# An encoder layer with attention and routed FFN: one step handles two head pairs and two FFN units

## The chip, the cores and the metric

The kernel runs on one core of a Trainium2 chip. The metric is the device time of one execution in microseconds (us). The engines are TensorE (PE, with its weight loads as PEld), VectorE (DVE), ScalarE (ACT), GpSimd (POOL) and SyncE (SP); each works through its own instructions in a fixed order and waits on semaphores.

## What is computed

For 32 sequences of 256 tokens with 128 features (8192 tokens), in float32:

```
xn  = layernorm(x)                                   # no gain, no bias
q,k,v = xn Wq + bq, xn Wk + bk, xn Wv + bv            # 16 heads of 64
s   = q k^T / 8, masked above the diagonal
att = softmax(s + mask, axis=2) v                     # axis=2: over the QUERIES, for each key
y1  = concat(heads) Wc + bc
p   = softmax(xn gate_w^T);  two experts of 8 by top-2 of p + gate_b, weights p
ffn(e, t) = swiglu((t w1_e^T + b1_e) * (t w3_e^T + b3_e)) w2_e^T + b2_e
            # swiglu(h) = g sigmoid(1.702 g) (l + 1), g = min(h_even, 7), l = clip(h_odd, -7, 7)
out = x + y1 + sum over the two experts of p_e ffn(e, xn) + ffn(shared, xn)
```

The softmax divides each key's column of scores by that key's own sum. So the kernel keeps keys on the partitions, and divides V's rows by the sums instead of the probabilities.

## The kernel before

A sequence is eight **steps**, one per pair of heads, 256 steps in all, and the lists of all engines are written out by the same loop over sequence `b` and step `s` (`sequence` in each engine's block). Beside the pair each step may have one FFN **unit**, 128 tokens through one expert: steps 0 and 1 the shared expert on the sequence's own tokens, steps 2 to 7 routed tiles, six a sequence. Routed tiles exist only in sequences 7 to 30 (`FIRST_R`, `END_R`): 24 x 6 = 144 tiles of two halves of 72. `Unit` says which unit a step has, `n` and `r` number the units and the routed ones.

In step s TensorE does, in this order (`sequence`, TensorE's): scores of pair s; values of pair s - 1 (`values`); the transpose of the last unit's activation (`unit_turn`); the two products with w1 and w3 of this step's unit (`unit_in`, 128 x 512 into bank `p_h`); q and k of pair s + 2 (`project_qk`); in every second step V of two pairs (`project_v`, 256 columns for each of two token tiles); the out-projection of pair s - 2; the transpose of the next gathered tile (`turn_xu`); and the product with w2 of unit s - 2 with its bias (`unit_out`). q, k, V, and the unit's first products are made by `three`: both factors are split into two float32r parts, and three products of parts are added. Scores, values and the rest are plain float32.

Scores of a pair lie in two banks, one for each head, `p_s0` and `p_s1`: 256 columns of keys 0 to 127, and 128 of keys 128 to 255, for which earlier queries are masked anyway. The two heads of a pair take the two halves of the array's rows. VectorE adds the mask and takes the minimum over queries in one custom instruction (`mask_and_max`), ScalarE takes the exponential with the sum beside it (`exps`, `denom`), VectorE inverts and scales V (`invert_denom`, `scale_values`), and the values matmuls write heads 128 x 256 into bank `p_o`, whose other half takes the transposed gathered tile. ScalarE copies q and k with their bias (`qk_evac`), heads, the transposes, and `weigh` scales a routed output by the token's weight. VectorE adds V's bias (`bias_values`) and the bias of w1 and w3 (`unit_product`, from `b13`, spread over all partitions), multiplies the two products, and does the clips and the gate of the unit.

GpSimd normalises x (`normalise`), scatters the routing's slots, gathers each routed tile from `xn_dram` (`gather`) and adds results into `sum_dram` (`add_tile`, `add_seq`); all adds are chained on `added`, so one starts when the one before has landed. SyncE loads and stores.

In sequences 0 to 6 the kernel also transposes x in 16 groups of four tiles (`turn_xn`, `gate`), splits the experts' weights (`turn_w13`, `split_w13`), takes statistics (`statistics`), and routes each half of the tokens on VectorE in 52 chained operations (`subtract_max` to `place_second`), spread over the steps by `routing_stages`, between a step's masks and its reciprocal.

Of the kernel before, what the change touches and what calls it, by code (L numbers as in the profile page):

```python
# [6 lines left out]
ALU = mybir.AluOpType  # L29
# [10 lines left out]
STEPS = PAIRS  # L40
# [10 lines left out]
R_PER_SEQ = STEPS - 2  # L51


def is_int(v):
    return isinstance(v, int)

def units_before(b):  # L60

    if is_int(b) and b <= FIRST_R:
        return 2 * b
    if is_int(b) and b > END_R:
        return 2 * FIRST_R + STEPS * (END_R - FIRST_R) + 2 * (b - END_R)
    return STEPS * b - (STEPS - 2) * FIRST_R


def adds_before(b):


    if is_int(b):
        if b <= FIRST_R:
            return max(b - 1, 0)
        n = FIRST_R - 1 + 1 + 3
        if b <= END_R:
            return n + 7 * (b - FIRST_R - 1)
        n += 7 * (END_R - FIRST_R - 1) + 4
        return n + (b - END_R - 1)
    return 7 * b + (FIRST_R + 3 - 7 * (FIRST_R + 1))  # L80


def add_index_of_seq(b):

    late = 3 if not is_int(b) or FIRST_R <= b < END_R else 0
    return adds_before(b + 1) + late


def add_index_of_tile(b, j):

    if j >= 3:
        return adds_before(b + 1) + j - 3
    late = 0 if is_int(b) and b == FIRST_R else 3
    return adds_before(b) + late + 1 + j


class Unit:


    def __init__(self, b, s, end):  # L100
        if s < 0:
            b, s = b - 1, s + STEPS
        routing = not is_int(b) or FIRST_R <= b < END_R
        there = not is_int(b) or 0 <= b < end
        self.shared = there and s < 2
        self.routed = there and s >= 2 and routing
        self.there = self.shared or self.routed
        self.tt, self.j, self.b = s, s - 2, b
        self.q = s % 2
        if self.there:  # L110
            self.n = units_before(b) + s
        if self.routed:
            self.r = R_PER_SEQ * (b - FIRST_R) + self.j


def build(nc, source, Wq, bq, Wk, bk, Wv, bv, Wc, bc, gate_w, gate_b, w1, b1, w3, b3, w2, b2,
# [9 lines left out]
    assert RT * HALVES == R_PER_SEQ * (END_R - FIRST_R)  # L126
# [6 lines left out]
    SCATTERS = 4  # L133
    SCATTERS_LATE = 9
    SLOTS_AFTER = 8
    SCATTER_STEPS = -(-2 * HT // SCATTERS)
    STATS_FIRST = 3
    STATS_PARTS = [slice(0, 2 * GROUP * STATS_FIRST), slice(2 * GROUP * STATS_FIRST, TILES)]
    SMALL, CONSTS = 7, 7
    RT_CHOSEN, RT_COUNTED, RT_STEPS = 25, 37, 52  # L140
# [6 lines left out]
    bias_dram = nc.dram_tensor("bias_dram", (NE, 2, 2 * P), F32).ap()  # L147
# [4 lines left out]
    with ctx:  # L152
# [6 lines left out]
        def sem(name):  # L159
# [15 lines left out]
        b13 = sb("b13", [P, NE * 4 * P])  # L175
        b2r = sb("b2r", [P, NE * P], F32R)
        bv_bb = sb("bv_bb", [P, H * DK])
        bqk = sb("bqk", [P, 2, PAIRS])
# [5 lines left out]
        bias13 = sb("bias13", [2 * NE, 2 * P])  # L184
# [25 lines left out]
        end_cmp = raw[:, 3, 0:RT * E].rearrange("p (j e) -> p j e", e=E)  # L210
# [13 lines left out]
        probs = sb("probs", [P, 2, 2, SW])  # L224
        neg_max = sb("neg_max", [P, 2, 2, KT])
        denom = sb("denom", [P, 2, KT, 2])
        rdenom = sb("rdenom", [P, 2, KT, 2])
        vb = sb("vb", [P, KT, 2 * P])
        vs = sb("vs", [P, 2, KT, P])
        headsT = sb("headsT", [P, 2, L])  # L230

        slot = sb("slot", [P, R_PER_SEQ, 2], I32)
        xu = sb("xu", [P, 2, P])
        xuT = [sb(f"xuT{part}", [P, 2, P], F32R) for part in range(2)]
        hb = sb("hb", [P, 4 * P])
# [4 lines left out]
        tg = sb("tg", [P, 2, P])  # L240
        act_a = sb("act_a", [P, 2, P])
        aT = sb("aT", [P, 2, P])
        yu = sb("yu", [P, 2, P])

        p_qk, p_v, p_s0, p_s1, p_o, p_acc, p_h, p_t = [ps(n) for n in
            ("p_qk", "p_v", "p_s0", "p_s1", "p_o", "p_acc", "p_h", "p_t")]
        p_s = [p_s0, p_s1]


        zeroed = sem("zeroed")  # L250
# [1131 lines left out]
```

## Time and profile before

| | us |
|---|---|
| median of three runs | 1244.62 (1243.55 to 1245.52) |
| the profiled execution | 1244.43 |
| its span | 1242.7 |
| TensorE busy / weight loads busy | 1140.0 / 957.1 |
| VectorE busy | 1004.4 |
| ScalarE busy | 926.4 |
| GpSimd busy | 631.5 |

Busy times are sums over the span in which the engine had at least one instruction under way; they overlap each other. Matmuls are pipelined and their ends are modelled, so what a matmul costs is read from the distance between starts, not from its length. A float32 matmul leaves two records. In lines of a profile, `L957` is line 957 of the kernel before; an arrow `<-` in brackets names what ended the idle time ahead of an instruction.

### The profile page before, as it was taken

Reading aid. Unit: us, or ns where it says so; the run is one execution under the profiler, and the core shown is the slowest. Engines: PE = TensorE matmul, PEld = TensorE weight load, DVE = VectorE, ACT = ScalarE, POOL = GpSimd, SP = SyncE. Lnnn points to the kernel's source line nnn. Section 1 sums busy time; section 2 is a strip of 40 time slices with the busy share of each in tenths; the row PEclk is TensorE's granted clock in tenths of the full one; section 3 lists DMA queues with packets and bytes.
Section 4 is the critical chain, followed back from the end, with each engine's and each line's share of the span. In section 5 each row is a group of like instructions: output and inputs, shape, how many; then the busy total and the mean of one; then the engine's idle time right before and its main releaser. Section 6 shows DMA issues by size and latency. Waiting matters only on the chain.

```text
span 1242.7 us, 33213 instructions
## 1 busy us (share of the span) xinstructions
PE 1140.0 (92%) x9202; PEld 957.1 (77%) x9202; DVE 1004.4 (81%) x4430; ACT 926.4 (75%) x3571; POOL 631.5 (51%) x669
## 2 busy tenths in 40 slices
PE   1889798899999999999999999999999999999996
PEld 1778676677888888888888888888888888888884
DVE  5777977866888888888888888888888888888883
ACT  2777576577777877777877777877777877877875
POOL 1334287775577765445444454454454544454531
PEclk9999899899999999999999999999999999999999
DMA  9786431001122222222222222322222212222213
GB/s 218 208 261 203 112 99 36 15 18 19 29 35 28 31 36 38 33 36 29 35 35 36 34 35 27 99 37 36 33 36 27 37 31 34 34 37 27 35 20 79
DMA packets 93855, 71.13 MB, mean 57 GB/s; under 512 B 19959, under 2 KB 86974, under 8 KB 93406
## 3 DMA queue, kind: packets, MB, share of 16 engines
q0 software_dynamic: 38208, 23.38, 15.2%
q1 hardware_dynamic: 47150, 41.45, 11.3%
q10 hardware_dynamic: 8320, 4.19, 1.3%
q8 instruction: 81, 1.33, 0.4%
q14 instruction: 96, 0.79, 0.2%
HBM read 42.33 MB, written 35.03 MB: 62 GB/s over the span
## 4 chain that ended last, share of the span: by engine, by line
PE 70%; DVE 13%; issue 7%; ACT 5%; SPq 2%; POOL 1%; DMA 1%; DVEq 1%; POOLq 0%; ACTq 0%
PE p_s L930 13%; PE p_o L957 13%; PE p_acc L967 7%; PE p_qk L794 4%; PE p_qk L796 4%; PE p_qk L795 4%; PE p_t L891 4%; ACT probs L711 4%; PE p_h L794 3%; PE p_h L795 3%; PE p_h L796 3%; DVE masked_s L1234 3%; PE p_t L904 3%; PE p_v L796 2%; PE p_v L794 2%
## 5 line engine op out<-in xcount | busy, mean ns | idle before, releaser
L711 ACT ACTIVATE probs<-masked_s,neg_max 128x256 f32<-128x256 f32 (+1 forms) x1024 | 455.5, 447 | 169.4 <-DVE neg_max L1234 163.2
L1234 DVE CUSTOM_DVE_ANT_0 masked_s<-p_s,mask 128x256 f32<-128x256 f32 (+1 forms) x1024 | 305.4, 353 | 46.9 <-PE p_s L930 45.8
L621 POOL DMA_INDIRECT sum_dram<-yu,slot x144 | 229.1, 1591 | 203.0 <-ACT yu L740 160.6
L957 PE MATMUL p_o<-probs,vs 128*64 128x256 f32 (+1 forms) x2048 | 225.6, 340 | 55.1 <-DVE vs L1256 35.6
L606 POOL DMA_INDIRECT xu<-xn_dram,slot x144 | 150.0, 1042 | 223.7 <-PE p_o L859 122.8
L930 PE MATMUL p_s<-qk 64*128 64x256 f32 (+1 forms) x2048 | 237.6, 351 | 0.1
L957 PEld LDWEIGHTS p_o<-probs,vs 128*64 128x64 f32 x2048 | 132.0, 137 | 126.8 <-DVE vs L1256 78.1
L700 ACT ACTIVATE qk<-p_qk,bqk 128x256 f32<-128x256 f32 x512 | 212.8, 471 | 5.1 <-DMA bv_bb<-in_L_attn_bv 3.7
L930 PEld LDWEIGHTS p_s<-qk 64*128 64x128 f32 x2048 | 177.0, 186 | 34.7 <-issue 3.4
L1270 DVE TENSOR_TENSOR hb<-p_h,b 128x512 f32<-128x512 f32 x208 | 143.3, 689 | 68.7 <-PE p_h L796 68.3
L711 ACT ACTIVATION_READ_ACCUMULATOR probs<-masked_s,neg_max 128x1 f32 x1024 | 194.1, 190 | 0.0
L967 PE MATMUL p_acc<-wc,headsT 128*128 128x128 f32 x1024 | 157.1, 276 | 2.5 <-DVE yout L1297 1.6
L794 PE MATMUL p_qk<-xT,wqkv 128*128 128x256 f32 x512 | 150.4, 294 | 3.7 <-DVE xT L1353 2.0
L587 POOL DMA_INDIRECT slots_dram<-pairs,slot_row x128 | 126.1, 985 | 39.7 <-issue 37.8
L796 PE MATMUL p_qk<-xT,wqkv 128*128 128x256 f32 x512 | 144.9, 283 | 0.0
L795 PE MATMUL p_qk<-xT,wqkv 128*128 128x256 f32 x512 | 144.0, 281 | 0.0
L967 PEld LDWEIGHTS p_acc<-wc,headsT 128*128 128x128 f32 x1024 | 136.6, 192 | 4.3 <-issue 3.0
L728 ACT ACTIVATE th<-gmin 128x128 f32<-128x128 f32 x208 | 64.4, 309 | 91.7 <-DVE gmin L1276 91.7
L794 PEld LDWEIGHTS p_qk<-xT,wqkv 128*128 128x128 f32 x512 | 97.6, 191 | 20.0 <-issue 7.9
L1256 DVE TENSOR_TENSOR vs<-vb,rdenom 128x256 f32<-128x256 f32 x256 | 107.4, 420 | 2.3 <-DVE rdenom L1249 0.3
L795 PEld LDWEIGHTS p_qk<-xT,wqkv 128*128 128x128 f32 x512 | 97.6, 191 | 8.8
L391 POOL TENSOR_SCALAR xg<-xg,moments,rstd 128x128 f32<-128x128 f32 x60 | 50.0, 867 | 103.1 <-DMA xg<-in_L_attn_source 88.5
(154 smaller groups left out, 2378.7 us busy)
## 6 DMA issues: line engine op xcount, KB each, us to landing
xnT_dram<-xnT SPq DMA_DIRECT2D x32, 256.0 KB, 3.0
xT<-xnT_dram SPq DMA_DIRECT2D x30, 256.0 KB
xg<-in_L_attn_source SPq DMA_DIRECT2D x16, 256.0 KB, 3.8
xs<-in_L_attn_source ACTq DMA_DIRECT2D x8, 512.0 KB, 6.0
xn_dram<-xg SPq DMA_DIRECT2D x16, 256.0 KB, 3.9
sum_dram<-yout POOLq DMA_DIRECT2D x32, 128.0 KB
xu<-xn_dram,slot POOLq DMA_INDIRECT x144, 2.6
sum_dram<-yu,slot POOLq DMA_INDIRECT x144
```

The source lines that it names most:

```text
L606: pool.indirect_dma_start(out=xu[:, u.j % 2, :], out_offset=None, in_=xn_dram[:, :], in_offset=bass.IndirectOffsetOnAxis(ap=slot[:, u.j, 0 ...
L621: pool.indirect_dma_start(out=sum_dram[:, :], out_offset=bass.IndirectOffsetOnAxis(ap=slot[:, u.j, 0:1].bitcast(U32), axis=0), in_=yu[:, u ...
L700: ins = act.activation(qk[:, p % 2, j, :], p_qk[:, j * L:(j + 1) * L], ACT.Identity, bias=bqk[:, j, p:p + 1])
L711: ins = act.activation(probs[:, p % 2, hh, cols], masked_s[:, p % 2, hh, cols], ACT.Exp, bias=neg_max[:, p % 2, hh, kt:kt + 1], scale=-1.0 ...
L794: pe.matmul(dst, stat[0], mov[0], start=start, stop=False, **kw)
L795: pe.matmul(dst, stat[1], mov[0], start=False, stop=False, **kw)
L796: return pe.matmul(dst, stat[0], mov[1], start=False, stop=stop, **kw)
L930: ins = pe.matmul(p_s[hh][:, QOFF[kt]:QOFF[kt] + QCOLS[kt]], qk[rows, p % 2, 1, kt * P:(kt + 1) * P], qk[rows, p % 2, 0, kt * P:L], start= ...
L957: ins = pe.matmul(p_o[rows, kt * P:L], vs[:, p % 2, kt, rows], probs[:, p % 2, hh, QOFF[kt]:QOFF[kt] + QCOLS[kt]], start=(kt == 0), stop=( ...
L967: ins = pe.matmul(p_acc[:, tt * P:(tt + 1) * P], headsT[:, p % 2, tt * P:(tt + 1) * P], wc[:, p, :], start=(p == 0 and tt == 0), stop=Fals ...
L1234: ins = dve.tensor_tensor_reduce(out=masked_s[:, p % 2, hh, cols], in0=p_s[hh][:, cols], in1=mask[:, 0:QCOLS[kt]], scale=-SCALE, scalar=-M ...
L1270: dve.tensor_tensor(hb[:, :], p_h[:, :], b13[:, at], ALU.add).then_inc(h_biased, 1)
```

## The change

A step (`dstep(k)`, k = 4 b + d) now handles two pairs, x = 0 and 1, and the two units of a **duo**: d = 0 the shared expert on both token tiles, d = 1 to 3 two routed tiles. There are 128 such steps. Stages are as late as before, but counted in these steps: values of k - 1, out-projection of k - 2.

- **Scores.** Three banks: `p_sa` and `p_sb` hold the first keys of both pairs for head 0 and head 1, `p_sk` all second keys. Masks and exponentials go in four parts of two.
- **Values, heads.** The values of both pairs fill `p_o` (512 columns), one copy takes them. V of both pairs is scaled straight from `p_v`; `vb` is gone.
- **Shared banks.** `p_qk` takes q and k of pair 0 of the next step and later the units' outputs; `p_v` takes q and k of pair 1 and later V. `p_o` takes both transposes after heads are copied. `p_t` is gone; x's groups and the gate use `p_h`.
- **Biases.** Normalised features add up to zero, so feature 127 is minus the sum of the others. Its row of the weights is subtracted from the others', feature 127 is set to 1, and its row of weights becomes the bias. For q, k, v that is done with a `pivot` matrix on TensorE, for w1 and w3 by GpSimd on the raw tiles (`fix_w13`). `b13`, `bv_bb`, `bqk` and their loads are gone.
- **Units.** ScalarE copies the w3 half of `p_h` (`copy_h3`), VectorE multiplies it with the w1 half in PSUM. Clips, tanh, gate, transposed copies and the split of the gathered tile are one instruction for both units.
- **Order.** Placement of groups, weights and routing is by tables; VectorE does statistics and routing at the end of its step. GpSimd reads slots directly, without a copy into `slot`.

The core of the diff (declarations, semaphores and the parts that only change their counts are left out):

```diff
+        group_turns = (0, 1, 2, 4, 5, 6, 8, 9, 10, 14, 16, 17, 18, 20, 21)
+        w13_turns = (2, 3, 6, 7, 10, 11, 14, 15)
+        max_at, first_at, second_at = (9, 22), (10, 23), (11, 24)
+        count_at, place_at, place_second_at = (12, 25), (13, 26), (14, 27)
...
             eng.wait_ge(xg_in[g % 2], 16 * (g // 2 + 1))
+            eng.memset(xg[:, g % 2, :, ROW:P], 1.0)
...
+            def fix_w13(e):
...
+                pool.tensor_tensor(w[:, :, :, 0:ROW], w[:, :, :, 0:ROW], w[:, :, :, ROW:P].to_broadcast([P, 2, 2, ROW]),
+                                   ALU.subtract).then_inc(raw_13_less, 1)
+                pool.wait_ge(raw_13_less, n + 1)
+                pool.tensor_copy(w[:, :, :, ROW], b13T[:, :, :, e]).then_inc(raw_13_fixed, 1)
...
-            for j, bias in enumerate((bq, bk)):
-                sp.dma_start(bqk[:, j, :], bias.rearrange("(c u) k -> (u k) c", u=2), allow_slow_non_contiguous=True).then_inc(small_in, 16)
-            sp.dma_start(bv_bb[:, :], bv.rearrange("h k -> (h k)").rearrange("(a n) -> a n", a=1).to_broadcast([P, H * DK])).then_inc(small_in, 16)
...
+            for i in range(3):
+                pe.wait_ge(raw_qkv_in[i], 16)
+                if i == 2:
+                    pe.wait_ge(qkv_lo, 1)
+                for k, bank in enumerate(qkv_banks[i]):
+                    ins = pe.matmul(bank[:, :], pivot[:, :], raw[:, i, 512 * k:512 * (k + 1)], start=True, stop=True)
+                ins.then_inc(qkv_turned, 1)
...
+                pe.wait_ge(qk_ready, 2 * k + 2)
+                if k >= 1:
+                    pe.wait_ge(masked, 4 * k)
+                first_keys(0, 0)
+                second_keys(0, 1)
+                second_keys(1, 1).then_inc(scores_second, 1)
+                first_keys(1, 0).then_inc(scores_first[0], 1)
+                first_keys(0, 1)
+                pe.wait_ge(scores_second, 2 * k + 1)
+                second_keys(0, 0)
+                first_keys(1, 1).then_inc(scores_first[1], 1)
+                second_keys(1, 0).then_inc(scores_second, 1)
```

TensorE's step:

```diff
+                scores(k)
+                if u.there:
+                    unit_in(u, 0, k)
+                project_qk(k + 1, 0)
+                values(k - 1)
+                project_qk(k + 1, 1)
+                if u.there:
+                    unit_in(u, 1, k)
+                if group_at(k - 1) is not None:
+                    gate(group_at(k - 1))
+                out_projection(k - 2)
...
+                    unit_turn(duo(k - 1))
+                if duo(k + 1).routed:
+                    turn_xu(duo(k + 1))
...
+                project_v(k)
+                if duo(k - 2).there:
+                    unit_out(duo(k - 2), k)
+                if group_at(k) is not None:
+                    turn_xn(group_at(k), k)
```

ScalarE's step:

```diff
+                if duo(k - 3).routed:
+                    weigh(duo(k - 3))
+                qk_evac(k + 1, 0)
...
+                    copy_h3(u, 0)
+                exps(k, 0)
+                heads_evac(k - 1)
+                qk_evac(k + 1, 1)
...
+                exps(k, 1)
+                if u.there:
+                    copy_h3(u, 1)
+                if duo(k + 1).routed:
+                    split_xu(duo(k + 1))
+                exps(k, 2)
+                exps(k, 3)
+                if duo(k - 1).there:
+                    evac_aT(duo(k - 1), duo(k + 1))
...
+                    tanh(u)
```

VectorE's step, with statistics, the sums of logits and the stages of the routing at its end:

```diff
+                mask_and_max(k, 0)
+                mask_and_max(k, 1)
...
+                    unit_product(u, 0)
+                mask_and_max(k, 2)
+                mask_and_max(k, 3)
+                if u.there:
+                    unit_product(u, 1)
+                    unit_clip_linear(u)
+                if duo(k + 1).routed:
+                    split_xu(duo(k + 1))
+                if u.there:
+                    unit_clip(u)
+                invert_denom(k)
+                scale_values(k)
...
+                    unit_gate(u)
...
+                    unit_linear(u)
...
+                    ins = statistics(g)
```

GpSimd's step, after `normalise` and `fix_w13`:

```diff
+                for i in range(2):
+                    if duo(k + 2).routed:
+                        gather(duo(k + 2), i)
+                    if duo(k - 3).routed:
+                        add_tile(duo(k - 3), i)
+                if k % DS == 2 and k > DS:
+                    add_seq(k // DS - 1)
+                for h in range(HALVES):
+                    scatter_slots(h, k)
```

The waits that decide in the walk through a step: `project_qk(k + 1, 0)` waits for `yu_ready` of the duo of k - 3, `project_v(k)` for the second copy of q and k, `unit_in(u, 1, k)` for the first product, and `unit_product(u, i)` for `copy_h3(u, i)`.

## Rows read from the trace of the kernel before

**Rows 1.** One line's own view, the copies of `yout` in the middle
```profile
L1297 DVE TENSOR_TENSOR yout<-p_acc,out_bias x25: 419/420/422, 314.6 to 1211.5; 128x256 f32<-128x256 f32 x25
```

**Rows 2.** Three stretches: us, busy us (x instructions) by engine, clock, DMA
```profile
34.60:314.60 280.00, 247.58 (x2001) 204.77 (x2001) 214.85 (x954) 192.45 (x710) 155.53 (x168) 0.96 0.37 106
314.60:1211.50 896.90, 866.05 (x7010) 731.28 (x7010) 761.53 (x3336) 709.89 (x2784) 466.61 (x480) 1.00 0.23 35
1211.50:1242.70 31.20, 19.23 (x159) 14.88 (x157) 12.14 (x59) 15.87 (x64) 3.25 (x3) 0.91 0.30 79
```

**Rows 3.** Who waited for whom, TensorE, 300 to 1200 us: us, times, longest
```profile
PE p_o L957 <- issue: 18.6, 50, 0.4
PE p_o L957 <- DVE vs L1256: 12.8, 24, 0.8
```

**Rows 4.** Timeline, 700 to 710 us: start, us, engine, line
```profile
700.80 0.28 DVE L1263 TENSOR_TENSOR xuT<-p_o,xuT 128x128 fp32r<-128x128 f32 x1
...
701.18 0.87 PE L957 MATMUL p_o<-probs,vs 128*64 128x256 f32 x8 [0.40 <-issue]
...
702.82 0.26 ACT L732 ACTIVATE aT<-p_t 128x128 f32<-128x128 f32 x1
...
702.98 0.37 ACT L720 ACTIVATE headsT<-p_o 128x256 f32<-128x256 f32 x1
...
703.24 0.51 ACT L711 ACTIVATE probs<-masked_s,neg_max 128x256 f32<-128x256 f32 x1
...
705.20 0.92 PE L930 MATMUL p_s<-qk 64*128 64x256 f32 x8
...
706.05 0.87 PE L957 MATMUL p_o<-probs,vs 128*64 128x256 f32 x8
...
706.85 0.33 PE L891 MATMUL p_t<-ident,act_a 128*128 128x128 f32 x1
...
707.72 0.28 PE L794 MATMUL p_qk<-xT,wqkv 128*128 128x256 f32 x1
...
708.42 0.61 PE L967 MATMUL p_acc<-wc,headsT 128*128 128x128 f32 x4
...
709.35 0.92 PE L930 MATMUL p_s<-qk 64*128 64x256 f32 x8
```

**Rows 5.** Groups by line and form: busy us, mean ns, idle before
```profile
L711 ACT ACTIVATE probs<-masked_s,neg_max 128x256 f32<-128x256 f32 (+1 forms) x1024 | 455.5, 447 | 169.4 <-DVE neg_max L1234 163.2
L700 ACT ACTIVATE qk<-p_qk,bqk 128x256 f32<-128x256 f32 x512 | 212.8, 471 | 5.1 <-DMA bv_bb<-in_L_attn_bv 3.7
L1270 DVE TENSOR_TENSOR hb<-p_h,b 128x512 f32<-128x512 f32 x208 | 143.3, 689 | 68.7 <-PE p_h L796 68.3
L391 POOL TENSOR_SCALAR xg<-xg,moments,rstd 128x128 f32<-128x128 f32 x60 | 50.0, 867 | 103.1 <-DMA xg<-in_L_attn_source 88.5
L695 ACT ACTIVATE xnT<-p_t 128x512 fp32r<-128x512 f32 x16 | 9.5, 595 | 12.9 <-PE p_t L831 12.9
L740 ACT ACTIVATE yu<-p_t,slot 128x128 f32<-128x128 f32 x144 | 51.9, 360 | 4.2 <-PE p_t L905 2.5 <-DMA sum_dram<-yu,slot 0.6
```

**Rows 6.** Timeline of GpSimd around four adds into `sum_dram`
```profile
409.79 1.59 POOL L621 DMA_INDIRECT sum_dram<-yu,slot  x1 [1.40 <-DMA sum_dram<-yu,slot]
...
413.84 1.58 POOL L621 DMA_INDIRECT sum_dram<-yu,slot  x1 [1.18 <-DMA sum_dram<-yu,slot]
...
725.76 1.59 POOL L621 DMA_INDIRECT sum_dram<-yu,slot  x1 [0.30 <-issue]
...
731.30 1.31 POOL L628 DMA_DIRECT2D sum_dram<-yout  x1 [1.82 <-DMA sum_dram<-yu,slot]
```

**Rows 7.** Timeline of the start, SyncE's queue and ScalarE
```profile
18.75 5.37 SPq L430 DMA_DIRECT2D bqk<-in_L_attn_bk  x1
...
31.98 0.84 ACT L700 ACTIVATE qk<-p_qk,bqk 128x256 f32<-128x256 f32 x2 [3.73 <-DMA bv_bb<-in_L_attn_bv]
```

**Rows 8.** Groups by form, the routing chain's first
```profile
L1151 DVE TENSOR_TENSOR scratch<-scratch,first_key 128x256 f32<-128x256 f32 x4 | 1.7, 430 | 0.1
```

More of the change, by code:

```diff
@@ L39 @@
 PAIRS = H // 2
-STEPS = PAIRS
+DS = 4
 E = 8
@@ L83, in add_index_of_seq @@
[L83 to L106, printed above, removed]
+D_PER_SEQ = DS - 1
@@ L174, in build @@
         gateT = sb("gateT", [P, 2, E], F32R)
[L175 removed]
+        pivot = sb("pivot", [P, P])
+        b13T = sb("b13T", [P, 2, 2, NE])
+        qkv_bias = [sb(f"qkv_bias{k}", [3, H * DK], F32R if k else F32) for k in range(3)]
         b2r = sb("b2r", [P, NE * P], F32R)
[L177 to L178 removed]
         gate_bb = sb("gate_bb", [P, E])
@@ L654, in _ @@
+            for k in range(LAST + 3):
+                dstep(k)
         @block.scalar
@@ new lines, in qk_evac, with exps @@
+            def qk_evac(k, x):
+                if k >= LAST:
+                    return
+                bank = (p_qk, p_v)[x]
+                if k >= 1:
+                    act.wait_ge(scores_first[1], k)
+                    act.wait_ge(scores_second, 2 * k)
+                act.wait_ge(qk_proj, 2 * k + x + 1)
+                act.activation(qk[:, x, :, :].rearrange("p j l -> p (j l)"), bank[:, :], ACT.Copy).then_inc(qk_ready, 1)
+            def exps(k, part):
+                if k >= LAST:
+                    return
+                if part == 0 and k >= 2:
+                    act.wait_ge(av_done, k - 1)
+                    act.wait_ge(rdenom_done, k - 1)
+                act.wait_ge(masked, 4 * k + part + 1)
+                for x, hh, kt in score_parts[part]:
@@ L785, in _ @@
             qk_evac(0, 0)
-            main_loop(act, sequence)
-            heads_evac(B - 1, PAIRS - 1)
+            qk_evac(0, 1)
+            for k in range(LAST + 1):
+                dstep(k)
         @block.tensor
@@ new lines, in project_v @@
+            def project_v(k):
+                if k >= LAST:
+                    return
+                b, d = divmod(k, DS)
+                if k + 1 < LAST:
+                    pe.wait_ge(qk_ready, 2 * (k + 1) + 2)
+                else:
+                    pe.wait_ge(v_scaled, k)
+                cols = slice(d * 2 * P, (d + 1) * 2 * P)
+                for kt in range(KT):
+                    dst = p_v[:, kt * 2 * P:(kt + 1) * 2 * P]
+                    ins = three(dst, [xT[b % 2][:, part, kt * P:(kt + 1) * P] for part in range(2)],
+                                [w[:, 2, cols] for w in wqkv], start=True, stop=True)
+                ins.then_inc(v_proj, 1)
@@ new lines, in values @@
+            def values(k):
+                if not 0 <= k < LAST:
+                    return
+                pe.wait_ge(v_scaled, k + 1)
+                if duo(k - 1).there:
+                    pe.wait_ge(aT_ready, duo(k - 1).n + 1)
+                if duo(k + 1).routed:
+                    pe.wait_ge(xuT_lo, duo(k + 1).r + 1)
+                if k in w13_turns:
+                    pe.wait_ge(wT_lo, w13_before(k + 1))
+                if k in w2_turns:
+                    pe.wait_ge(w2T_ready, w2_before(k + 1))
+                for x in range(2):
+                    for kt in range(KT):
+                        for hh in range(2):
+                            rows = slice(DK * hh, DK * (hh + 1))
+                            ins = pe.matmul(p_o[rows, x * L + kt * P:(x + 1) * L], vs[:, k % 2, kt, x * P + DK * hh:x * P + DK * (hh + 1)],
+                                            probs[:, k % 2, x, hh, QOFF[kt]:QOFF[kt] + QCOLS[kt]],
+                                            start=(kt == 0), stop=(kt == KT - 1), skip_group_check=True)
+                ins.then_inc(av_done, 1)
@@ L1044, in _ @@
-            values(B - 1, PAIRS - 1, None)
-            out_projection(B - 1, PAIRS - 1)
+            for k in range(LAST + 2):
+                dstep(k)
         @block.vector
```

1021 lines of the change are left out of this document (466 added, 555 removed).

## The prediction

> **What bounds the kernel now.** I read the busy times first: TensorE is busy for 1140 of 1242.7 us, the others far less. Then I cut the span at the copies of the attention output, `yout`, one per sequence. Its 25 copies from 314.6 to 1211.5 us enclose 24 sequences, so one sequence of eight steps with routed units takes 37.37 us [rows 1]. In that stretch TensorE is busy 866.05 of 896.9 us at a granted clock of 1.00: 30.9 us idle, 1.29 us a sequence [rows 2]. So the middle is TensorE's, to 3.4%. From 34.6 to 314.6 us it idles 32.4 us of 280, and there VectorE is busy 214.85 us [rows 2].
>
> The waits of TensorE between 300 and 1200 us are one wait, ahead of the value matmuls (L957) [rows 3]. The profile names `vs`, or nobody. The timeline shows another: the value matmuls of 701.18 start right after VectorE has ended its part of `xuT` (L1263, 700.80 + 0.28), which `values` awaits because both lie in bank `p_o`. In the next step nothing waits: scores start at 705.20, values at 706.05 [rows 4].
>
> **TensorE's own work.** From the starts in [rows 4] a step is: scores 0.85, values 0.80, turn and unit product 0.87, projections of q and k 0.70, then 0.93 for out-projection, turning the gathered tile and unit output (708.42 to 709.35). Every second step adds V's projection, six matmuls like the projection's six, 0.70. Two steps: 2 x 4.15 + 0.70 = 9.0 us. The other way round, 37.37 - 1.29 = 36.08 us a sequence is 9.02 us for two steps, so the pieces are complete.
>
> The change keeps every one of these matmuls and merges two steps. Scores: in 0.85 us run 256 + 256 + 128 + 128 columns, half of them on each half of the rows. If the halves run side by side, streaming needs 384 columns; the projections show 0.70 / 6 = 0.117 us for 256 columns in one pass, and float32 then takes four (the values' 0.80 for as many columns allows no more), so 384 x 4 x 0.117 / 256 = 0.70 us, leaving about 0.15 us of entry and exit. The new order pairs one 256 on the one half with two 128s on the other. If each half goes on by itself, eight matmuls cost 2 x 0.70 + 0.15 = 1.55, that is 0.15 less than 1.70; with the exit hidden better, 0.2 less. Values keep their pairing, 1.60 becomes 1.45. The turns of two units stand together: about 0.1 less. I take 0.4 us less per duo, 8.6 to 8.7 us. Bounds: 0.6 less, and 0.3 more if unequal partners wait for each other (a rival below).
>
> The bias of V, of q and k and of w1/w3 costs TensorE nothing in the loop, since the 128th feature was multiplied anyway.
>
> **VectorE per two steps.** Removed: `vb` and two `hb`, all three 512 wide, 0.689 each [rows 5], 2.07 us. The product now reads PSUM and a copy, in the same 256 elements. Scaling V, the clips, the gate and the splits are done once at double width, so their fixed parts fall: about 1 us more. VectorE was at 761.53 of 896.9 us [rows 2], 7.9 us of 9.34; it falls to about 5. It is no bound in the middle.
>
> **ScalarE per two steps.** Removed: four `qk` copies (0.471 each), two of heads, of `xuT`, of `aT`. Added: two `qk` copies of 512, one of 512 for heads, two `h3` copies of 256. A 512 copy lasts 0.595 [rows 5]. Back to back a copy of 128 takes 702.98 - 702.82 = 0.16 us and one of 256 takes 703.24 - 702.98 = 0.26 [rows 4]; 512 is then 0.50 by the same slope. Exponentials stay: eight of 0.447 on average (L711) [rows 5], 3.6 us. Sum: `weigh` 2 x 0.36 at most, `qk` 1.0, `h3` 0.52, exps 3.6, heads 0.50, `xuT` 0.26, `aT` 0.26, tanh 0.35: 7.2 us, against 7.4 before (709.89 of 896.9). It fits into 8.7, but ScalarE takes its work in one fixed order and now closes a ring: `weigh` frees bank `p_qk`, TensorE projects into it (0.70 plus about 0.3 until its end is seen), ScalarE copies it. Ring: 7.2 + 1.0 + 0.2 of semaphores = 8.4 us. That is 0.3 below TensorE's 8.7. The second ring, from values over the second projection (0.70), its copy, exps 1 to 3 (2.6), reciprocal and scaling (0.9) back to the next values, is 1.45 + 0.70 + 0.3 + 0.5 + 2.6 + 0.3 + 0.9 + 0.3 = 7.1. The new wait on `scores_second` in the middle of the scores is for a matmul three places earlier: hidden. The wait for `xuT` ahead of the values is gone, since it is now for the unit that TensorE has already used in this step; nothing else is late there, `vs` is ready 1 us early. I keep 0.7 us a sequence for jitter where 1.29 stood.
>
> Middle: 36.08 - 4 x 0.4 = 34.5, plus 0.7 = 35.2 us a sequence, 2.2 less, x 24 = **52 us gained**.
>
> **GpSimd.** `slot` copies go (144). Adds into `sum_dram` are chained: each waits for the one before. Their spacing when the DMA released the next was 413.84 - 409.79 = 4.05 us and at worst 731.30 - 725.76 = 5.54 [rows 6]. Seven adds a sequence: 28 to 39 us, at 4.4 it is 31, under 35.2. Two now fall into one step of 8.7 (8.8 at 4.4), but every fourth step has none of a tile, and `yu` has room for two duos. Counted at nothing; its cover is 4 us a sequence.
>
> **Before the routed part.** There 21 of 28 duos have no unit. TensorE's share is 2 x (0.85 + 0.80 + 0.70) + 0.88 + 0.70, less the merging, 6.0 us; but the order scores, masks, exps, scaling, and only then the next masks gives a ring: masks 0.7, four groups of exps 3.6, heads and `qk` copies between them 1.0, semaphores 0.3, reciprocal and scaling 0.9 = 6.5, say 6.8 us. Seven duos with a shared unit take 7.8. That is 143 + 55 = 198 us. What VectorE does at the end of a step comes on top, since the next masks stand behind it: statistics, 8 groups of operations less the first three, 5 x 2.1; splitting w1/w3, 8 x 1; routing, twice 52 chained operations of 0.43 at most ([rows 8] is the first of 33 kinds), some 19 us each, of which about 0.7 a step is hidden, so 35 us for both; turning 15 groups 5 us. GpSimd has 64 scatters, normalising at 0.867 a tile [rows 5] and now eight repairs of a weight tile: I put a stall of 5 us. 198 + 10 + 8 + 35 + 5 + 5 = 261 us. Before, routing ran while ScalarE did the exponentials, and the same stretch took 280 - 10 (the `yout` of sequence 6 is copied in the third step of sequence 7) = 270. Gain 9; bounds 25 gained, 10 lost. I take **10**.
>
> **Start.** SyncE issues q's and k's bias columns for some 6 us (L430, 5.37 for one), and ScalarE's first copy waited until 31.98 for `bv_bb` [rows 7]. Both go: up to 5 us. In their place three bias rows are loaded ahead of the weights (about 1), six pivot matmuls of 512 columns, which by the projection's pace and four passes are 0.94 each (1.9 if TensorE is at the lower of its two levels there), and the repair of the shared w1/w3 on GpSimd after it has landed: 512 elements, between 0.7 (VectorE's time for as many, L1270) and 3.5 us (4 x 0.867, L391), then the gate's. TensorE's transposes, `xT` and the first projection follow it. And the first step needs two pairs. -4 to +6; I take **2 lost**.
>
> **End.** After 1211.5 us TensorE is busy for 19.23 of 31.2 us [rows 2]: these steps without units are held by masks, exps and scaling as well, once a pair instead of once a duo. I take 2 gained of the 12 idle, bounds 0 and 4; the last two pairs drain through the same chain as before.
>
> Sum: 1242.7 + 2 - 10 - 52 - 2 = 1180.7; the profiled execution took 1244.43, 1.7 more than its span, and stands 0.2 below the median. **1182 us**.
>
> **Rivals.**
> *Unequal partners wait.* Each pair of scores matmuls, one on each half of the rows, ends together. The trace shows only equal pairs, so it does not exclude it. Then the eight cost four slots of 256 columns, 4 x 0.47 = 1.87 plus 0.15, 2.0 instead of 1.5: about 0.45 a duo for some 100 duos that are TensorE's, 40 to 45 us lost: 1225.
> The Trainium skill, "TensorE: Matmul & The Clock Gate", "Part 3: Packing small matmuls — row/col tiling", says that only weight loads are pulled ahead, while matmuls begin and end in program order ("pc-monotone in start AND end"). By that rule a 128 behind a 256 can't end first, and 1225 would be the sum, not 1182; no trace here has a pair of unequal length.
> *The add chain binds.* Contended by gathers, an add takes 5.2 instead of 4.4: 7 x 5.2 = 36.4 a sequence, 1210. For it: 5.54 was seen; against: 4.05 too, with the smaller distances when nothing queued between.
> *Slower: ScalarE's ring.* Take each copy at its full length rather than back to back, because each now waits for something fresh: `weigh` 0.72, `qk` 1.19, `h3` 0.74, exps 3.6, heads 0.6, the rest 1.2, projection and its end 1.1, four waits of 0.2, and the wait for the gathered tile's turn, which stands behind the out-projection, 0.6: 9.75 us a duo. From 9.34 on it costs; at 9.75 1.6 us a sequence, 39 in all, with no gain elsewhere but 10: 1242.7 + 39 + 2 - 12 + 1.7 = 1273. Against: ScalarE had 187 us of idle time in the middle.
> *More than forecast.* No idle left, 0.6 less a duo: 33.7 a sequence, 1147.
>
> **How the numbers follow.** Forecast 0.55 (1165 to 1205), unequal partners 0.20, add chain 0.08, ScalarE's ring 0.10, more 0.07. The range 1148 to 1230 leaves out the ring and half of the last. A difference under 0.2% can't be told from none; faster by more 0.88, within 0.02, slower 0.10.
>
> **What would show it.** Right: `yout` copies 35.2 us apart; no wait ahead of L957's counterpart; eight scores matmuls in 1.5 to 1.6 us; VectorE near 5 of 8.7. Wrong: scores at 2.0; TensorE idle ahead of the first projection for ScalarE's `yu` or `qk`; GpSimd's adds released only by the DMA; the start of the loop past 40 us.

## The result, and the profile after

The changed kernel takes 1238.31 us (median of 11 runs, 1232.27 to 1241.34), the kernel before beside it 1243.55 (1241.94 to 1246.47): a ratio of 0.9946, interval 0.9928 to 0.9963. It is 5 us (0.5%) faster, where 62 were forecast, and outside the range. The profiled execution, 1241.34 us with a span of 1239.3, is the slowest of the eleven, 3 us above the median.

The page of the kernel after, busy time by engine and three rows of the span in 40 slices:

```profile
PE 1133.6 (91%) x9216; PEld 975.3 (79%) x9216; DVE 740.2 (60%) x3358; ACT 865.9 (70%) x3118; POOL 586.3 (47%) x562
...
PE   3777987998799998999989999999999999999996
...
POOL 2110313657245666566666555445444445444432
PEclk9788898998899999999999999999999999999998
```

A slice is 31 us. TensorE idles in the first eleven slices (341 us), at a lower granted clock, and a little in two later ones, near 480 and 635 us. The windows of the kernel after, with columns as in [rows 2]: the steps before the routed part, 266.1 us of the middle in which sequences are late, and the rest of the middle.

```profile
33.00:334.00 301.00, 244.61 (x1901) 208.44 (x1901) 168.28 (x777) 167.64 (x593) 109.33 (x158) 0.90 0.30 85
...
459.10:725.20 266.10, 248.13 (x2046) 213.01 (x2045) 156.34 (x701) 194.82 (x707) 163.22 (x137) 1.00 0.23 34
725.20:1179.50 454.30, 454.30 (x3798) 395.71 (x3797) 288.49 (x1301) 361.84 (x1313) 221.20 (x171) 1.00 0.25 40
```

The last is the middle as the change meant it: TensorE has no idle time. Its 13 sequences take 454.3 / 13 = 34.95 us each, against 37.37 [rows 1] and 35.2 forecast. VectorE is busy for 288.49 / 52 = 5.5 us of a duo's 8.74 there (about 5 were forecast) and ScalarE for 361.84 / 52 = 7.0 (7.2). The copies of `yout`, which answer to [rows 1]:

```profile
L1271 DVE TENSOR_TENSOR yout<-p_acc,out_bias x25: 415/417/419, 354.9 to 1212.6; 128x256 f32<-128x256 f32 x25
```

But the first of them comes at 354.9 instead of 314.6, and seven of the sequences, those from 459.1 to 725.2 us, take 36.0 to 39.5 us: 266.1 - 7 x 34.95 = 21.5 us too many. The sum by stages, in us of each profiled execution (the routed part begins with the scores of duo-step 28; before, with the step that does the same pair, at about 304.6):

| stage | before | forecast | after | three moves (below) |
|---|---|---|---|---|
| start to first scores | 34.6 | 36.6 | 33.0 | 32.9 |
| to the routed part | 270 | 260 | 301.1 | 244.9 |
| from there to the end | 938 | 884 | 905.2 | 881.9 |
| span | 1242.7 | 1180.7 | 1239.3 | 1159.7 |

**The early stage.** TensorE's waits from 33 to 334 us (us in total, times, longest):

```profile
PE p_h L794 <- issue: 23.9, 9, 4.8
PE p_h L748 <- DVE hgl L1244: 7.7, 3, 4.6
PE p_v L748 <- ACT qk L642: 6.8, 2, 5.4
PE p_o L756 <- ACT headsT L665: 5.3, 1, 5.3
PE p_h L748 <- DVE logits L1201: 4.2, 3, 3.0
```

L794 is the turn of the next four token tiles, L1201 the sum of the gate's logits. Gate and turn share bank `p_h`, so the turn waits for the sum. That is not new: before, both used `p_t`, with the same wait. New is how close they stand. Timelines of the kernel before, gate, sum and next turn:

```profile
107.65 0.26 PE L840 MATMUL p_t<-gateT,xnT 128*128 128x16 f32 x1
...
109.76 0.22 DVE L1223 TENSOR_REDUCE logits<-p_t 128x32 f32<-128x64 f32 x1
...
112.67 0.60 PE L831 MATMUL p_t<-ident,xg 128*128 128x128 f32 x4
```

Gate and next turn belonged to different steps, with scores and values between them, and the sum had ended 2.7 us ahead of the turn. Now both stand in one merged step (`gate(group_at(k - 1))`, then `turn_xn(group_at(k), k)` at its end), and the sum between them is at the end of VectorE's step. What `p_h` adds is that a unit's first product waits for the sum too, the 4.2 us above. The profile names nobody for 23.9 us; the timeline of VectorE, then of TensorE, shows it, in a step whose gate began at 102.87:

```profile
109.22 0.20 DVE L1224 RECIPROCAL rdenom<-denom 128x8 f32<-128x8 f32 x1 [5.57 <-ACT probs L654]
...
110.40 0.39 DVE L1068 RECIPROCAL rstd<-rstd 128x40 f32<-128x40 f32 x1
110.83 0.22 DVE L1201 TENSOR_REDUCE logits<-p_h 128x32 f32<-128x64 f32 x1
```

```profile
106.69 0.41 PE L750 MATMUL p_v<-wqkv,xT 128*128 128x256 f32 x1
111.15 1.09 PE L794 MATMUL p_h<-ident,xg 128*128 128x128 f32 x4 [4.05 <-issue]
112.17 0.79 PE L847 MATMUL p_sa<-qk 64*128 64x256 f32 x1
```

VectorE stands for 5.57 us in front of the reciprocal, until the last exponential, and does the 0.22 us sum behind it, though its input was there. TensorE's turn needs that sum, and the next scores stand behind the turn. Of the 5.57 us, 2.8 are a square root on ScalarE with two table loads (1.28 + 0.24 + 1.28), which this step alone has; the turn of 58.26 waited 4.84 us without them. The step takes 16.0 us here, and 11.7 with the sum moved (e1, below). Three windows; the third figure from the end is the granted clock:

```profile
105.00:107.00 2.00, 2.00 (x10) 1.81 (x9) 0.00 (x0) 1.96 (x4) 0.00 (x0) 0.50 1.85 573
108.00:111.00 3.00, 0.00 (x0) 0.00 (x0) 1.71 (x5) 1.46 (x8) 0.15 (x2) 1.00 0.00 0
111.10:113.50 2.40, 2.35 (x12) 2.05 (x14) 0.00 (x0) 0.00 (x0) 2.40 (x5) 0.50 0.04 11
```

After 4.05 us without work the turn and the scores behind it run at 0.50, the lower of TensorE's two levels (1.2 of 2.4 GHz). But the level was 0.50 already for V's projection at 105 to 107 us, which came behind an idle stretch of 1.86 us (until 102.87) and the small matmuls of the gate, and 1.00 was granted while TensorE idled. So these rows don't put the lower clock down to one wait.

**The scatters.** From 400 to 1150 us TensorE waited for one thing only, apart from 3.6 us:

```profile
PE p_o L956 <- DMA xu<-xn_dram,slots: 14.3, 11, 1.8
```

That is the gathered tile. GpSimd's timeline between two adds, in the same sequence:

```profile
516.05 1.29 POOL L564 DMA_DIRECT2D sum_dram<-yout  x1 [2.61 <-DMA sum_dram<-yu,slots]
...
521.59 0.99 POOL L534 DMA_INDIRECT slots_dram<-pairs,slot_row  x1 [0.30 <-issue]
...
526.71 1.06 POOL L534 DMA_INDIRECT slots_dram<-pairs,slot_row  x1 [0.30 <-issue]
528.07 0.98 POOL L545 DMA_INDIRECT xu<-xn_dram,slots  x1 [0.30 <-issue]
529.35 1.64 POOL L558 DMA_INDIRECT sum_dram<-yu,slots  x1 [0.30 <-issue]
```

Five scatters stand together (1.28 us each, 6.5 us from 521.59 to 528.07), and the next gather and the next add of the chain stand behind them. Ahead of them came three adds (507.81, 511.88, 516.05), each of which waited for the one before. `scatters_at` puts 0, 1, 1 and 5 into the four steps of a sequence.

The scatters run from 346.2 to 695.3 us, yet the first three sequences with them, to 459.1, are not late. A lead is used up first. The second gather of the pair behind the block of five, in these three sequences:

```profile
373.12 1.00 POOL L545 DMA_INDIRECT xu<-xn_dram,slots  x1 [0.30 <-issue]
...
412.36 0.99 POOL L545 DMA_INDIRECT xu<-xn_dram,slots  x1 [0.30 <-issue]
...
451.41 0.99 POOL L545 DMA_INDIRECT xu<-xn_dram,slots  x1 [0.30 <-issue]
```

They are 39.2 and 39.1 us apart, while TensorE's sequence takes 34.95. TensorE turns these tiles at 385.62, 420.57 and 455.51, so 12.5, 8.2 and 4.1 us later; then it waits. Between 459.1 and 725.2 us it idles for 18.0 us, of the 21.5 lost; in the other 3.5 it counts as busy, and why is open.

### The profile page after: what moved, and what is told of

Its sections match the earlier page's. It is cut to its first block, busy times and chain, and to the rows that moved or that the text cites. A ratio compares the mean times of both kernels' runs of the same rounds, so it can differ in the third digit from the quotient of the medians.

```text
span 1239.3 us, 29206 instructions
## 1 busy us (share of the span) xinstructions
PE 1133.6 (91%) x9216; PEld 975.3 (79%) x9216; DVE 740.2 (60%) x3358; ACT 865.9 (70%) x3118; POOL 586.3 (47%) x562
## 4 chain that ended last, share of the span: by engine, by line
PE 58%; DMA 13%; issue 8%; ACT 7%; POOL 7%; DVE 6%; SPq 1%; POOLq 0%; ACTq 0%; DVEq 0%
DMA sum_dram<-yu,slots 11%; PE p_o L902 9%; PE p_sa L847 6%; PE p_acc L916 6%; ACT probs L654 4%; PE p_v L748 4%; PE p_h L748 4%; POOL slots_dram L534 3%; PE p_v L750 3%; PE p_sk L852 3%; PE p_v L749 3%; PE p_h L750 3%; PE p_h L749 3%; PE p_qk L748 2%; PE p_sb L847 2%
## 5 line engine op out<-in xcount | busy, mean ns | idle before, releaser
L558 POOL DMA_INDIRECT sum_dram<-yu,slots x144 | 231.0, 1604 | 277.7 <-DMA sum_dram<-yu,slots 142.9
L852 PE MATMUL p_sk<-qk 64*128 64x128 f32 x1024 | 176.2, 294 | 0.0
L545 POOL DMA_INDIRECT xu<-xn_dram,slots x144 | 143.2, 995 | 60.4 <-issue 39.9
L847 PE MATMUL p_sa<-qk 64*128 64x256 f32 x512 | 152.0, 419 | 3.6 <-issue 3.6
L852 PEld LDWEIGHTS p_sk<-qk 64*128 64x128 f32 x1024 | 149.6, 196 | 5.9
L847 PE MATMUL p_sb<-qk 64*128 64x256 f32 x512 | 137.9, 391 | 0.0
L1215 DVE CUSTOM_DVE_ANT_0 masked_s<-p_sk,mask 128x128 f32<-128x128 f32 x512 | 117.2, 285 | 0.0
L1215 DVE CUSTOM_DVE_ANT_0 masked_s<-p_sa,mask 128x256 f32<-128x256 f32 x256 | 97.6, 419 | 22.1 <-PE p_sa L847 21.9
L847 PEld LDWEIGHTS p_sa<-qk 64*128 64x128 f32 x512 | 90.0, 195 | 18.0 <-issue 9.3
L1215 DVE CUSTOM_DVE_ANT_0 masked_s<-p_sb,mask 128x256 f32<-128x256 f32 x256 | 97.8, 420 | 0.4
```

Source lines behind the costliest of these rows:

```text
L545: pool.indirect_dma_start(out=xu[:, u.r % 2, i, :], out_offset=None, in_=xn_dram[:, :], in_offset=bass.IndirectOffsetOnAxis(ap=slots[:, t, ...
L558: pool.indirect_dma_start(out=sum_dram[:, :], out_offset=bass.IndirectOffsetOnAxis(ap=slots[:, 2 * u.r + i, 0:1].bitcast(U32), axis=0), in ...
L847: return pe.matmul(p_s[hh][:, x * L:(x + 1) * L], qk[rows, x, 1, 0:P], qk[rows, x, 0, :], start=True, stop=True, skip_group_check=True)
L852: return pe.matmul(p_sk[:, (2 * hh + x) * P:(2 * hh + x + 1) * P], qk[rows, x, 1, P:L], qk[rows, x, 0, P:L], start=True, stop=True, skip_g ...
L1215: ins = dve.tensor_tensor_reduce(out=masked_s[:, x, hh, cols], in0=scores, in1=mask[:, 0:QCOLS[kt]], scale=-SCALE, scalar=-MASKED, op0=ALU ...
```

## The experiments

**Three moves: the sum, the scatters, the routing.** Each alone on the changed kernel, then together. Edits are shortened here and below, and two stand side by side.

```diff
 # e1: VectorE's step                      # e2: GpSimd's step
+    sum_logits(group_at(k - 1))           -    return (0, 1, 1, 5)[k % DS]
     split_xu; unit_clip                   +    return (2, 2, 3, 0)[k % DS]
     invert_denom(k)                            add_tile(duo(k - 3), i)
...                                        +    scatter_slots(1, k, i, i + 1)
-    sum_logits(group_at(k - 1))
```

e3 moves `statistics`, `gate_softmax`, `choose_first` to `place_second` ahead of `invert_denom(k)`.

> Only the place of the logits' sum in VectorE's step moves: from its end (behind statistics and the weight split) to right behind the last mask. Theory A (the shared bank p_h holds TensorE up: the turn of the next token group waits for that sum, 28.7 us of waits in the trace after, and the low granted clock of steps 0 to 27 follows from the idle time): those waits go almost wholly, the 28 steps after the first scores take 270 to 280 us instead of 301, and the time is 1210 to 1220. Theory B (the ring masks, exponentials, reciprocal, scaling, next masks sets these steps and the turn waits only because it comes last): the wait moves to the next scores or the next projection, and the time stays within 5 us of 1238.

Measured 1203.03 us (1201.31 to 1205.41), 0.9675 of the kernel before (0.9657 to 0.9693): 35 us less than the changed kernel, more than theory A said. (Differences of stages below are between profiled executions, differences of times between medians.) The early stage falls from 301.1 to 266.9 us and the waits at L794 for the sum are gone, of which 5.3 us come back as waits of the gate (L802, 4.0 before, 9.3 now); theory B falls. Behind the early stage another 5.3 us are gone (899.9 instead of 905.2): the seven late sequences lose 16.2 us instead of 21.5. The window of the early stage:

```profile
33.00:299.40 266.40, 231.84 (x1899) 199.35 (x1895) 169.21 (x776) 167.93 (x595) 109.52 (x158) 0.94 0.34 97
```

Between the two windows 22 us are idle time (56.4 to 34.6), and 13 are the same 1900 matmuls done in 231.8 us instead of 244.6, at a granted clock of 0.94 instead of 0.90.

> Only the places of the second half's 64 scatters change: one behind each of the seven adds of a sequence, instead of 0, 1, 1 and 5 in its four steps. Theory A (GpSimd's order: the block of five, 6.4 us, stands ahead of the next gathers, and these come late by as much): sequences 11 to 18 take 35.0 us instead of 36.0 to 39.5, and the time falls by 18 to 24 us, to 1215 to 1220. Theory B (the scatters' transfers themselves slow the adds and gathers in the DMA queue, wherever they stand): these sequences stay at 38 us or more, some of it later, and the time stays at 1235 to 1240.

Measured 1214.87 us (1211.27 to 1219.41), 0.977 (0.9738 to 0.9803). From the first `yout` of the 25 on all sequences but the first and the last take 34.9 to 35.0 us. Eight of them, the seven that were late and the one ahead of these, take 279.6 / 8 = 34.95:

```profile
418.50:698.10 279.60, 279.60 (x2338) 243.56 (x2337) 178.63 (x802) 222.57 (x808) 181.58 (x151) 1.00 0.24 36
```

As many scatters as before go through the same queue, and none costs anything: it was their place. Theory A. The early stage, which this edit leaves as it was, took 296.0 us instead of 301.1; so much can differ between two executions of the same code.

> Only VectorE's order changes: statistics and the chained operations of the routing stand ahead of the reciprocal of the denominators, so under ScalarE's exponentials, instead of at the end of the step. The logits' sum stays at the end. Theory A (they are in the ring of the step, since the next masks stand behind them): the routing steps (11 to 15 us now) fall to 9 to 11, the statistics steps 0 to 4 lose about 1.5 us each, and the time falls by 15 to 25 us, to 1213 to 1223. Theory B (only the chain's length counts, wherever it stands, since values wait for the scaling behind it): at most 5 us gained.

Measured 1208.67 us (1206.36 to 1214.25), 0.9729 (0.9701 to 0.9757): 30 us less. The early stage takes 278.2 us, 22.9 less; another 12.4 us lie behind it (892.8 instead of 905.2), where only six sequences are late, by 12.2 us together instead of 21.5, and the first step of the routed part takes 8.0 us instead of 10.0; why fewer are late is open. The sum's waits stay (18.5 us at L794), so this is a cause of its own.

> The three moves together. If each acts on a wait of its own, the gains add but for some 10 us that the first and the third share: 50 to 65 us below 1238, that is 1175 to 1190, with the early stretch near the 261 us and the sequences near the 35.2 us that were forecast. If the early stretch is bound by a thing that none of them touches (TensorE's low granted clock by itself, or GpSimd's normalising and first scatters), it stays above 285 us and the time above 1200.

Measured 1162.64 us (1160.05 to 1163.54), 0.9342 of the kernel before (0.9323 to 0.9361), 76 us below the changed kernel. The early stage loses 56.2 us, where e1 and e3 alone lose 34.2 and 22.9: they add, to within the 5 us by which executions differ. The three gains in time, 35, 23 and 30 us, do not add: e1 and e3 had also shortened the late sequences, by 5.3 and 9.3 us, and e2 removes that loss for all. Its two windows, early and middle:

```profile
33.00:278.00 245.00, 224.12 (x1902) 192.68 (x1904) 170.35 (x784) 167.60 (x592) 108.93 (x157) 0.97 0.37 105
...
296.60:1132.80 836.20, 835.93 (x6995) 728.27 (x6994) 532.10 (x2395) 665.66 (x2419) 455.13 (x362) 1.00 0.24 37
```

The early idle time is 20.9 us, and the middle has 0.3 us of it in 836. From the routed part on the kernel is TensorE's; before it, 8.5% of the stage is still idle.

**What a group of matmuls on half the array costs.** On the kernel with the three moves, the joining that the change did is undone in two places.

```diff
 # e5                              # e6
     project_qk(k + 1, 0)              first_keys(0,0) second_keys(0,1)
-    values(k - 1)                     first_keys(0,1) second_keys(0,0)
+    values(k - 1, 0)              +   unit_in(duo(k), 0, k)
     project_qk(k + 1, 1)              second_keys(1,0) first_keys(1,1)
+    values(k - 1, 1)                  first_keys(1,0) second_keys(1,1)
```

> On the kernel with the three moves (1162.6 us): the values of a duo are two groups of eight again, one ahead of the second projection of q and k, one behind it. Theory A (each group of matmuls on half the columns pays about 0.15 us of entry and exit, so that joining two saves 0.15 a duo): 96 duos that are TensorE's wholly and some 30 that are so partly give 15 to 19 us, 1178 to 1182. Theory B (the middle got faster because its waits went, 1.29 us a sequence before, not by joining groups): within 3 us of 1162.6.

Measured 1205.49 us (1203.14 to 1210.9), 0.9697 (0.9665 to 0.9729): 43 us more, above both. A sequence takes 36.3 us, 0.34 a duo, with TensorE busy all of 700 us. The timeline has the rest:

```profile
868.02 0.29 PE L751 MATMUL p_qk<-xT,wqkv 128*128 128x256 f32 x1
868.24 0.87 PE L903 MATMUL p_o<-probs,vs 128*64 128x256 f32 x8
869.04 0.39 PE L749 MATMUL p_v<-xT,wqkv 128*128 128x256 f32 x1
869.26 0.28 PE L750 MATMUL p_v<-xT,wqkv 128*128 128x256 f32 x1
869.38 0.28 PE L751 MATMUL p_v<-xT,wqkv 128*128 128x256 f32 x1
```

Two groups last 2 x 0.80 = 1.60 us and one lasts 1.45: 0.15. But the last full matmul before a group takes 868.24 - 868.02 = 0.22 us until the group starts, and the first behind it 869.26 - 869.04 = 0.22, where its neighbours take 0.12. Each border costs 0.10 outside the group too: 0.15 + 0.10 + 0.10 = 0.35. The Trainium skill, "TensorEngine Tiling (Array Packing)", "Key Properties", says that a change of the tiling mode drains the engine; the trace agrees, and this is its price here.

> On the same kernel: the eight scores of a duo are two groups of four, one a pair, with the first gate and linear product of the unit between them. Theory A (two groups last 2 x 0.85 as before, one lasts 1.51): 0.19 a duo, 18 to 24 us, 1181 to 1187. Theory B (the width in columns alone counts): within 3 us of 1162.6. If the first masks, which now come later, hold up the exponentials, it is more than either.

Measured 1250.93 us (1249.0 to 1254.77), 1.0061 (1.0038 to 1.0084): 88 us more, four times theory A. A sequence takes 38.2 us, 0.81 a duo, again without idle time on TensorE. The weight loads show a part of it:

```profile
867.56 0.29 PEld L853 LDWEIGHTS p_sk<-qk 64*128 64x128 f32 x2 [0.25 <-PE p_sk L853]
```

In a group of four, the wait that keeps both halves out of one bank at the same time is in front of the last matmul, with one matmul between it and the one that it waits for: that group lasts 1.19 us (866.79 to 867.98). In the second group two lie between, and it lasts 0.96. Together 2.15 against 1.51 for the eight is 0.64, and with the two borders of a visit at 0.1 each that makes 0.84 of the 0.81 measured. Against groups of 0.85, as in [rows 4], the order within my groups of four makes 0.34 + 0.11 = 0.45 of it, over half: the run does not measure what the joining saved.

**ScalarE's ring.**

```diff
+    act.activation(raw[:, 2, ...], bank[:, :], ACT.Copy)   # x == 0, k >= 28
     act.activation(qk[:, x], bank[:, :], ACT.Copy)
```

> On the same kernel: ScalarE copies each first bank of q and k twice from step 28 on (100 further copies of 128x512, 0.5 to 0.6 us each), the spare copy ahead of the one that is waited for. It lengthens the ring of weighing, projection, copy and exponentials. Theory A (as forecast, the ring takes 8.4 us of the 8.74 of a step): 0.2 to 0.3 us a step, 20 to 30 us, 1183 to 1193. Theory B (the ring has the room that ScalarE's idle time of 1.8 us a step suggests): within 3 us of 1162.6.

Measured 1163.2 us (1161.8 to 1163.93), 0.9344 (0.9327 to 0.9362), against 1162.64: nothing. The 100 copies are in the trace at 599 ns each, and the sequences stay at 34.9. Each moves the copy that TensorE's next scores need by 0.50 us (867.33 to 867.83), and TensorE still has no wait from 400 to 1100 us. So the ring that the prediction put at 8.4 us, 0.3 below a step's 8.74, has at least 0.5 us of room.

> On the same kernel: the statistics of step 0 go back to the step's end, since their data come late there and the first scaling stands behind them (step 0 takes 11.7 us with them ahead, 9.5 in the kernel in which only the sum was moved). Theory A: 2 us less, 1160.5. Theory B (step 0 waits for something else, the later steps take it back): within 0.5 us of 1162.6.

Measured 1162.49 us (1158.86 to 1166.26), 0.933 (0.9301 to 0.9359): no difference that can be told. Step 0 takes 11.8 us with the statistics at its end, 11.7 in e4 and 9.5 in e5 with them ahead, so they are not what sets it.

**One visit for scores and values.** If a border is dear, scores and values should stand side by side again, as they did before the change.

```diff
 # e9, TensorE                     # e10, as well
     scores(k)                     +   exps(k, 0); copy_h3(u, 0); exps(k, 1)
+    values(k - 1)                     qk_evac(k + 1, 0)
     unit_in(u, 0, k)              -   exps(k, 0) ... exps(k, 1)
     project_qk(k + 1, 0)              mask_and_max(k, 0)
-    values(k - 1)                 +   unit_gate, unit_linear of duo(k - 1)
```

> On the kernel with the three moves: TensorE does the values of the duo before right behind the scores, and the unit's first product and both projections of q and k after them. The two kinds of matmul on half the array then stand in one visit. Each visit costs, by the values apart (1.35 us a sequence for four further visits), 0.34 us. Theory A (a visit less saves 0.3 a duo and nothing is late): 35 us less, about 1128. Theory B (the ring of values, projection, copy, exponentials, scaling, values closes: 1.5 + 1.5 + 0.4 + 5.6 + 1.1 = 10.1 us against 8.7 with today's orders of ScalarE and VectorE, since the projection that ScalarE waits for first comes 1.5 us later): 0.8 to 1.4 us a duo, 1260 to 1340.

Measured 1344.69 us (1343.27 to 1345.21), 1.0795 (1.0777 to 1.0813): the ring closes, 40.2 us a sequence. TensorE's waits from 400 to 1100 us:

```profile
PE p_h L749 <- DVE hgl L1245: 60.3, 70, 1.2
PE p_o L903 <- DVE vs L1234: 22.1, 70, 0.5
```

> The same order of TensorE, and with it ScalarE does the first two groups of exponentials ahead of its copy of q and k, and VectorE does gate and product of the unit behind the first mask of the next step. The ring is then masks, exponentials with the copies between them, reciprocal, scaling: 0.4 + 7.0 + 1.1 + 0.3, within the 9.9 us from one scores to the values behind the next. Theory A: the sequence falls from 34.95 to about 33.7, 35 us in all, 1128. Theory B (a wait of some tenths remains in each step, for the scaling or for the unit's second product): 1145 to 1170.

Measured 1165.64 us (1165.15 to 1167.72), 0.9364 (0.9347 to 0.938). Its window of 700 us in the middle:

```profile
400.00:1100.00 700.00, 687.34 (x5840) 605.64 (x5839) 450.90 (x2000) 556.64 (x2021) 378.32 (x301) 1.00 0.25 39
```

TensorE is busy for 34.4 us a sequence, 0.55 less, and idles for the same 0.6: 35.0. That is 0.14 a duo, less than half of the 0.34 expected: scores (64x128) and values (128x64) cut the array in two ways, and no run here measured the border between those two by itself. TensorE's waits in these 700 us are 5.9 us for the scaled values and 4.4 us ahead of the scores, for which the profile names nobody: they eat what the border gives. It is theory B's case, with waits of the size that cancels the gain.

> The control for the last: the three moves and VectorE's order alone, gate and product of the unit behind the first mask of the next step. TensorE has no wait in the middle, so both theories say the same there, 34.95 us a sequence; the early steps may gain, since masks no longer stand behind the unit: 1158 to 1163.

Measured 1160.97 us (1160.34 to 1165.38), 0.9332 (0.9308 to 0.9356): as expected, the same as the three moves alone. It is the lowest median, but it can't be told from those of e4, e7 and e8.

## Why the prediction was wrong

**TensorE's own work in the middle: right.** 34.95 us a sequence for 35.2, but by two errors that cancel, which is luck. The joining gives 36.08 - 34.95 = 1.13 us a sequence, 0.28 a duo, not 0.4; and no jitter is left, where 0.7 was kept. The scores of a duo last 1.51 us (863.09 to 864.60) where 1.5 was worked out, the values 1.45 as forecast.

**Unequal partners: they do not wait.** Timeline of TensorE after, start of a duo's scores:

```profile
863.09 0.48 PE L847 MATMUL p_sa<-qk 64*128 64x256 f32 x1
863.09 0.49 PE L852 MATMUL p_sk<-qk 64*128 64x128 f32 x2
863.40 0.38 PE L847 MATMUL p_sa<-qk 64*128 64x256 f32 x1
863.42 0.38 PE L852 MATMUL p_sk<-qk 64*128 64x128 f32 x2
```

Each float32 matmul has two records. Both of the 128-column one fit beside the first of the 256-column one; the next 128 starts on its half (863.42) while the 256 is still going. The rival's price was 2.0 us for the eight. The rule of the Trainium skill, "TensorE: Matmul & The Clock Gate", "Part 3: Packing small matmuls — row/col tiling", that matmuls begin and end in program order, did not bear on the time of this pattern: the measurement decides. It sides with the Trainium skill, "TensorEngine Tiling (Array Packing)", "Key Properties", by which tiles work independently.

**Before the routed part: the step that failed.** The prediction added up VectorE's chain and charged what stands at the end of its step to the next masks only: 261 us. It looked at who waits for VectorE's masks, and not at who waits for the small operation queued behind the reciprocal. The merged step holds both the gate of one group and the turn of the next, which had stood in different steps; so TensorE waits in that step for the sum of the logits, which VectorE does behind a reciprocal that waits for ScalarE. This wait was put at nothing. It cost 34 us (e1), most of the 41 by which the stage missed its 260.

The rest of the 261 came out within 6 us: with only the logits' sum moved the stage takes 266.9 us, not much further off than executions differ, and the shortest steps of e4 take 6.5 to 6.9 us where the ring was put at 6.8. The 23 us that e3 gains by statistics and routing are no second miss: the prediction had paid for them where the change put them (10 and 35 us). A term was missing beside it: of the 56 us that e4 gains here, 35.5 are idle time and 20.5 the same matmuls at a higher granted clock (0.97 for 0.90), which the prediction had nowhere for this stage; that the idle time lowers the clock is inferred from e1, e3 and e4, in which both fell together, and no run held one of them fixed.

**GpSimd, counted at nothing: the second step that failed.** "Its cover is 4 us a sequence" was the sum of seven adds against the sequence. That sum was right (they are 4.1 us apart, 503.73, 507.81, 511.88, 516.05), and from 725 us on the cover holds. What was left out is what else stands in the same queue: with five scatters in a row ahead of the gathers GpSimd fell 4.2 us a sequence behind, used up its lead in three sequences and made seven late, 21.5 us. With the same scatters behind adds, where GpSimd waits anyway, the loss is gone (e2).

**Start and end.** The start lost nothing: GpSimd's repair of the shared weight tile takes 1.03 us, near the lower bound of 0.7, the first scores come at 33.0 instead of 34.6 us: 1.6 gained where 2 lost was taken. After the last `yout` of the 25, 26.7 us instead of 31.2, but that mark stands later in its duo now, so the stage is better read in the table: 905.2 - 21.5 = 883.7 us for 884.

**ScalarE's ring** did not close (e7). The terms of that rival add up to 10.55 us and not to 9.75, which makes it no likelier: e7 rules out either. The add chain bound only where scatters stood in its queue.

**The sum with both failed steps mended.** No run has e1's and e2's moves without e3's. An estimate from e1: its span of 1199.3 less the 16.2 us of its late sequences is 1183.1, for the 1180.7 of the prediction. The kernel with all three moves takes 1163 us, 19 below the forecast, mainly because e3's move also hides work that the prediction had paid for, and because the start gained. The form of the argument held, and two queues that it had not walked through decided.

## What to carry to other kernels

When a change merges steps, list for each shared bank who writes it next and what frees it, and look up where that freeing operation stands in its engine's order: one of 0.22 us, which a step's distance had hidden, cost 34. An engine's sum being under the step says nothing about bursts: spread issues that can wait behind ones that wait anyway. A merged step doubles what can stand between an operation and its consumer.

## What the runs showed of the hardware

A change between matmuls on the full array and on half of it costs 0.10 us at each side outside the group and about 0.15 within (e5), 0.34 together for a further visit of eight 128x64 matmuls in float32. A group of four on half the rows with a semaphore wait ahead of its last matmul took 1.19 us with one matmul between the wait and the one awaited, and 0.96 with two (e6), against 0.85 without a wait [rows 4]; in the group of eight, with two between, none shows in its 1.51 us. Idle time of TensorE in the early stage went with a granted clock of 0.90 (56 us idle of 301); with 21 us idle of 245 it was 0.97 (e4), and as many matmuls, 1902 for 1901, took 224.1 us instead of 244.6.
